# Score chunks of four heads at most, multiplied in turn in two row groups of 64

**Trace summary.** How to read it: one execution, slowest core, us unless ns; L and a number is a source line. 1 busy time by engine, 2 the same in 40 slices (tenths; PEclk the granted TensorE clock), 3 DMA queues, 4 the chain that set the end, 5 groups by cost and what they waited for, 6 DMA issues and landing times.

```text
span 1355.8 us, 34201 instructions
## 1 busy us (share of the span) xinstructions
PE 1237.9 (91%) x11635; PEld 1026.8 (76%) x11636; DVE 895.0 (66%) x2612; ACT 571.7 (42%) x1165; POOL 260.1 (19%) x374
## 2 busy tenths in 40 slices
PE   4898999988789999999999999999996999999996
PEld 3777777777678888788887888888874777777784
DVE  4787767767656575665756666665564766777773
ACT  4565555555432242422424242422233555555552
POOL 5024334333320000000000000000023234333410
PEclk9999878878789999999999999999997999999998
DMA  9334324324443031120311313100112122222210
GB/s 306 121 127 144 124 87 141 123 88 151 167 169 96 31 102 54 55 93 31 99 58 61 94 63 93 32 31 32 52 47 74 54 78 77 74 75 79 78 37 24
DMA packets 81590, 119.32 MB, mean 88 GB/s; under 512 B 27229, under 2 KB 49645, under 8 KB 79468
## 3 DMA queue, kind: packets, MB, share of 16 engines
q1 hardware_dynamic: 63740, 60.97, 14.6%
q0 software_dynamic: 12592, 48.00, 10.8%
q10 hardware_dynamic: 5184, 9.44, 1.8%
HBM read 64.46 MB, written 47.19 MB: 82 GB/s over the span
## 4 chain that ended last, share of the span: by engine, by line
PE 81%; DVE 7%; issue 6%; SPq 2%; ACT 2%; DMA 1%; POOL 0%; ACTq 0%; DVEq 0%; another core or an unknown queue 0%; POOLq 0%
PE bank L1714 28%; PE bank L1727 14%; PE bank L1541 7%; PE bank L1475 6%; PE bank L1397 5%; PE bank L1528 3%; PE bank L1460 3%; PE bank L1458 3%; PE bank L1417 3%; PE bank L1481 2%; PE bank L1552 1%; PE bank L1501 1%; PE bank L1539 1%; DVE bm L1051 1%; PE bank L1443 1%
## 5 line engine op out<-in xcount | busy, mean ns | idle before, releaser
L1714 PE MATMUL bank<-tiles,we 128*128 128x256 f16 x3456 | 414.9, 273 | 9.8 <-issue 8.8
L1714 PEld LDWEIGHTS bank<-tiles,we 128*128 128x128 f16 x3456 | 336.0, 98 | 59.2 <-issue 19.6
L915 ACT ACTIVATE tiles<-bank 128x256 f32<-128x256 f32 x288 | 110.5, 384 | 361.0 <-PE bank L1714 350.1
L1327 DVE SCALAR_TENSOR_TENSOR tiles<-bank,tiles 128x256 f32<-128x256 f32 x288 | 122.0, 423 | 181.8 <-ACT tiles L915 180.6
L1727 PE MATMUL bank<-we,tiles 128*128 128x256 f16 x1728 | 231.1, 273 | 6.2 <-DVE tiles L1331 5.3
L1727 PEld LDWEIGHTS bank<-we,tiles 128*128 128x128 f16 x1728 | 162.8, 98 | 39.1 <-DVE tiles L1331 16.7
L1051 DVE TENSOR_REDUCE bm<-bank 128x4 bf16<-128x308 f32 x256 | 116.9, 475 | 89.1 <-PE bank L1460 64.2
L1475 PE MATMUL bank<-qT,kbd 128*128 128x256 f16 x960 | 164.4, 292 | 2.1 <-issue 1.1
L456 DVE TENSOR_TENSOR pr<-pr 128x512 f16<-128x512 f32 x160 | 108.5, 682 | 31.9 <-ACT pr L777 30.4
L1333 DVE TENSOR_TENSOR tiles<-tiles 128x256 f16<-128x256 f32 x288 | 122.6, 426 | 9.8
L1475 PEld LDWEIGHTS bank<-qT,kbd 128*128 128x128 f16 x960 | 98.0, 104 | 23.3 <-issue 2.6
(11 more groups left out here) (189 smaller groups left out, 1682.3 us busy)
## 6 DMA issues: line engine op xcount, KB each, us to landing
expert_out<-zeros SPq DMA_DIRECT2D x16, 896.0 KB
tiles<-expert_in SPq DMA_DIRECT2D x37, 256.0 KB, 2.7
wes<-in_guT POOLq DMA_DIRECT2D x9, 1024.0 KB, 5.2
expert_out<-tiles ACTq DMA_DIRECT2D x36, 256.0 KB, 2.0
pr<-in_guT POOLq DMA_DIRECT2D x7, 1024.0 KB
yg<-in_dnT POOLq DMA_DIRECT2D x7, 1024.0 KB
xin<-in_x SPq DMA_DIRECT2D x16, 256.0 KB
xb<-in_x SPq DMA_DIRECT2D x16, 256.0 KB, 2.9
```

The source lines that it names most:

```text
L915: act.activation(ge[:, fc % 2], bank[1 + fc % 3][:, 0:S], ACT.Gelu, scale=INV).then_inc(s.gelu, 1)
L1327: dve.scalar_tensor_tensor(a32[:, fc % 2], bank[1 + fc % 3][:, S:2 * S], INV, ge[:, fc % 2], ALU.mult, ALU.mult).then_inc(s.product, 1)
L1714: last = pe.matmul(bank[1 + fc % 3][:, half * S:(half + 1) * S], gate_up[:, par, c, i, col:col + P], xT[:, j, c], start=n == 0, stop=n == 5)
```

**Old kernel.**

- time, median of 3 runs: 1359.1 us (1356.18 to 1359.79)
- the profiled execution: 1357.35 us, its span 1355.8 us
- TensorE matmul busy: 1237.9 us, 91%
- TensorE weight load busy: 1026.8 us, 76%
- VectorE busy: 895.0 us, 66%
- ScalarE busy: 571.7 us, 42%
- mean granted TensorE clock: 0.947
- the chain that ended last: TensorE 81%, VectorE 7%, issue 6%

**Computes.**

```python
x = x + tanh(g_xattn[0]) * cross_attention_0(layernorm(x), ctx, mask0)   # 16 heads, 77 keys
x = x + tanh(g_ffn[0])   * mixture_of_8_experts_top2(layernorm(x))
x = x + tanh(g_xattn[1]) * cross_attention_1(layernorm(x), ctx, mask1)
x = x + tanh(g_ffn[1])   * real(ifft(fft(layernorm(x)) @ w_freq)) + ...

def cross_attention(h, ctx, mask):
    q, k, v = heads(h @ Wq), heads(ctx @ Wk), heads(ctx @ Wv)
    p = softmax(where(mask, -1e9, q @ k.T) / 4)
    return (p @ v) @ Wo + bo
```

**Patch.** The keys' chunks now start at columns 0, 128, 360, 488 and 244 of the 616. Chunks 0 and 1 hold keys of heads 0 to 3 alone (channel rows 0 to 63), 2 and 3 keys of heads 4 to 7 alone (rows 64 to 127); the fifth, the rest, spans both, and owns columns 256 to 359. The rests of both halves c form group 0. Of each half the two lower and the two upper chunks form a group each; lower and upper products, of 64 rows, are issued in turn, each group into two banks of its own (4 and 5, 6 and 7, 2 and 3, 4 and 5). The mask products come first there and start the sums. The order of the work in a step changes on TensorE, ScalarE and VectorE.

```diff
--- before.py
+++ after.py
@@ -45,9 +45,11 @@
 GP = 2 * H // 4
 ROWS = HC * S2
 ROUTE = 5
-CHUNKS = (0, P, 2 * P, 3 * P, ROWS - P)
+REST = 4
+CHUNKS = (0, P, ROWS - 2 * P, ROWS - P, (ROWS - P) // 2)
 NCH = len(CHUNKS)
 GS = KC * NCH // 2
+GROUPS = (((0, REST), (1, REST)), ((0, 0), (0, 1)), ((0, 2), (0, 3)), ((1, 0), (1, 1)), ((1, 2), (1, 3)))
 NW = 8
 PASSES = ((0, 0), (0, 1), (1, 0))
 POOL_LOW = ()
@@ -68,13 +70,13 @@
 
 def head_pieces():
 
-    done, found = 0, []
+    found = []
     for j, start in enumerate(CHUNKS):
+        first, end = (2 * P, ROWS - 2 * P) if j == REST else (start, start + P)
         for hh in range(HC):
-            r0, r1 = max(start, done, hh * S2), min(start + P, (hh + 1) * S2)
+            r0, r1 = max(first, hh * S2), min(end, (hh + 1) * S2)
             if r0 < r1:
                 found.append((j, hh, r0 - start, r0 - hh * S2, r1 - r0))
-        done = start + P
     return found
 
 
@@ -160,9 +162,10 @@
-        bank = [ctx.enter_context(nc.psum_tensor(f"bank{i}", [P, 512], F32)) for i in range(8)]
+        banks = [ctx.enter_context(nc.psum_tensor(f"bank{i}", [P, 2, 512], F32)) for i in range(4)]
+        bank = [banks[i // 2][:, i % 2] for i in range(8)]
         b_t, b_proj, b_small = bank[0], bank[1], bank[2]
-        b_s, b_top, b_pv = bank[3:5], bank[5], bank[6:8]
+        b_top, b_pv = bank[5], bank[6:8]
         b_f = bank[3:6]
 
 
@@ -441,6 +444,18 @@
             return (src[0:S2].rearrange("p (b h d) -> p b h d", b=2, h=H),
                     vall[:, b0:b0 + 2, 0], vall[:, b0:b0 + 2, 1])
 
+        def score_place(g, j):
+
+            if g == 0:
+                return bank[3][:, j * S:(j + 1) * S]
+            return banks[(0, 2, 3, 1, 2)[g]][:, j, 0:S]
+
+        def score_group(g):
+
+            if g == 0:
+                return bank[3].rearrange("p (j n) -> p j n", j=2)
+            return banks[(0, 2, 3, 1, 2)[g]][:, :, 0:S]
+
         def low_done(b, g):
 
             mine = [k for k in range(GS) if (k in POOL_LOW) == (g in POOL_LOW)]
@@ -773,8 +788,10 @@
                 if not (isinstance(b.n, int) and b.n < 1):
                     act.wait_ge(s.weighted_values, b.n * GS + (g + 1 - GS))
                 slot = (b.par + g) % 2
-                act.activation(pr32[:, slot], b_s[slot][:], ACT.Exp, scale=ROOT)
-                act.activation(pr[:, g, 0], b_s[slot][:], ACT.Exp, scale=ROOT).then_inc(s.weights, 1)
+                act.activation(pr32[:, slot].rearrange("p (j n) -> p j n", j=2), score_group(g),
+                               ACT.Exp, scale=ROOT)
+                act.activation(pr[:, g, 0].rearrange("p (j n) -> p j n", j=2), score_group(g),
+                               ACT.Exp, scale=ROOT).then_inc(s.weights, 1)
 
             def bulk_high(layer, n):
 
@@ -812,10 +829,11 @@
                     a_hi(pv)
                 expo(b, 0)
                 expo(b, 1)
+                expo(b, 2)
                 if front:
                     h_hi(nx)
-                expo(b, 2)
                 expo(b, 3)
+                expo(b, 4)
                 if front:
                     q_hi(nx)
                 if tail:
@@ -824,7 +842,6 @@
                     v_spread(nx, 0)
                 if tail:
                     tail_out(pv)
-                expo(b, 4)
                 if pre:
                     h_norm(b.after(2))
                 if front:
@@ -1161,21 +1178,19 @@
                     renorm(pv)
                 if pre:
                     pre_stats(b.after(2))
+                w_low(b, 3)
+                w_low(b, 4)
                 if front:
                     q_low(nx)
                     maxima(nx, 0)
                     maxima(nx, 1)
                     maxima(nx, 2)
                     maxima(nx, 3)
-                w_low(b, 3)
-                if front:
-                    maxima(nx, 4)
                 if pre:
                     pre_norm(b.after(2))
                 if front:
+                    maxima(nx, 4)
                     maxima(nx, 5)
-                w_low(b, 4)
-                if front:
                     maxima(nx, 6)
                     maxima(nx, 7)
                 if tail:
@@ -1467,33 +1482,51 @@
                                         bm[:, t], identb[:])
                 last.then_inc(s.mask_turned, 1)
 
-            def scores(b, g):
-
-                def keys(j):
-                    c, start = (2 * g + j) // NCH, CHUNKS[(2 * g + j) % NCH]
+            def score_keys(b, ki, c, chunk):
+
+                flat = kbd[:, b.par, ki, c].rearrange("p h k -> p (h k)")[:, CHUNKS[chunk]:CHUNKS[chunk] + P]
+                return flat if chunk == REST else flat[chunk // 2 * 64:chunk // 2 * 64 + 64]
+
+            def masked(g, j, start):
+
+                c, chunk = GROUPS[g][j]
+                first = c * ROWS + CHUNKS[chunk]
+                keys = mhead[:].rearrange("p h k -> p (h k)")[:, first:first + P]
+                return pe.matmul(score_place(g, j), keys, mrhs[:], start=start, stop=not start)
+
+            def scores_rest(b):
+
+                pe.wait_ge(s.queries_low, b.n + 1)
+                pe.wait_ge(s_kbd[b.par], 16 * HC * (b.half + 1))
+                for j in range(2):
+                    c = GROUPS[0][j][0]
                     for n, (ki, qi) in enumerate(PASSES):
-                        pe.matmul(b_s[(b.par + g) % 2][:, j * S:(j + 1) * S],
-                                  kbd[:, b.par, ki, c].rearrange("p h k -> p (h k)")[:, start:start + P],
-                                  qT[:, b.par, qi, c], start=n == 0, stop=False)
-
-                def masked(j):
-                    c, start = (2 * g + j) // NCH, CHUNKS[(2 * g + j) % NCH]
-                    return pe.matmul(b_s[(b.par + g) % 2][:, j * S:(j + 1) * S],
-                                     mhead[:].rearrange("p h k -> p (h k)")[
-                                         :, c * ROWS + start:c * ROWS + start + P],
-                                     mrhs[:], start=False, stop=True)
-
-                if g == 0:
-                    pe.wait_ge(s.queries_low, b.n + 1)
-                    pe.wait_ge(s_kbd[b.par], 16 * HC * (b.half + 1))
-                if g >= 2:
-                    pe.wait_ge(s.weights, b.n * GS + (g - 1))
+                        pe.matmul(score_place(0, j), score_keys(b, ki, c, REST), qT[:, b.par, qi, c],
+                                  start=n == 0, stop=False)
+                    if j == 0:
+                        pe.wait_ge(s.mask_ready, b.n + 1)
+                    last = masked(0, j, False)
+                last.then_inc(s.scores, 1)
+
+            def scores(b, c):
+
+                g = 1 + 2 * c
+                if c == 0:
+                    if isinstance(b.i, int) and b.i == 0:
+                        pe.wait_ge(s.bulk_low, NU * (b.layer + 1))
+                else:
+                    pe.wait_ge(s.weights, b.n * GS + 2)
                 for j in range(2):
-                    keys(j)
-                    if g == 0 and j == 0:
-                        pe.wait_ge(s.mask_ready, b.n + 1)
-                    last = masked(j)
-                last.then_inc(s.scores, 1)
+                    for u in range(2):
+                        masked(g + u, j, True)
+                for j in range(2):
+                    for n, (ki, qi) in enumerate(PASSES):
+                        for u in range(2):
+                            rows64 = slice(u * 64, (u + 1) * 64)
+                            last = pe.matmul(score_place(g + u, j), score_keys(b, ki, c, 2 * u + j),
+                                             qT[rows64, b.par, qi, c], start=False, stop=n == 2)
+                            if j == 1 and n == 2:
+                                last.then_inc(s.scores, 1)
 
             def spread(b, c):
 
@@ -1507,18 +1540,15 @@
                 if g == 0:
                     if not (isinstance(b.n, int) and b.n < 1):
                         pe.wait_ge(s.attended, b.n)
-                    pe.wait_ge(s.values_spread, KC * b.n + 1)
-                    if isinstance(b.i, int) and b.i == 0:
-                        pe.wait_ge(s.bulk_low, NU * (b.layer + 1))
+                    pe.wait_ge(s.values_spread, KC * b.n + 2)
+                    pe.wait_ge(s.weights, b.n * GS + 3)
                     flat = zeros[:].rearrange("p t n -> p (t n)")[:, P:P + H * (DH + 1)].bitcast(F16)
                     for t in range(QT):
                         pe.matmul(b_pv[t][:, 0:H * (DH + 1)], flat[:, 0:P], flat[:, 0:H * (DH + 1)],
                                   start=True, stop=False)
-                if 2 * g <= NCH < 2 * g + 2:
-                    pe.wait_ge(s.values_spread, KC * b.n + 2)
                 pe.wait_ge(*low_done(b, g))
                 for j in range(2):
-                    c, chunk = (2 * g + j) // NCH, (2 * g + j) % NCH
+                    c, chunk = GROUPS[g][j]
                     mine = [n for n in range(NPC) if PIECES[n][0] == chunk]
                     n0, n1 = mine[0], mine[-1] + 1
```

(29 more changed lines are left out.)

**Estimate beforehand.** The prediction took TensorE as most often setting the attention steps' time: pairs save 1.3 us a step, less 0.5 us for the new order, so 0.8 x 32 = 26 us and 1359 - 26 = 1333 us, range 1302 to 1372.

**After the run.** Run time went up by 2.0%.

The change takes 1384.39 us (median of 8 runs, 1381.65 to 1389.62) where the kernel before, timed beside it, takes 1358.08 us: a ratio of 1.020 with an interval of 1.018 to 1.022. It is slower by 26 us. In the experiments, on two chips, the kernel before takes 1348 to 1350 us; timed again there, the change takes 1383.4 us, a ratio of 1.025 (1.021 to 1.029). Experiments are compared by these ratios, and with the change on those chips.

What follows compares the result with a forecast made beforehand.

Steps and rivals of the forecast that it cites:

- Two products of 64 rows in two row groups: Key products in attention steps: 24 now fill 64 rows each, alternating between array halves and banks; both of a pair stream together.
- The saving: TensorE's key products: twelve pairs instead of 24 single ones save 12 x 0.11 = 1.3 us a step, 42 us over 32 steps.
- the 0.5 us a step for all that the new order costs: Taken off each step for score products saved where lost, two residues ahead of query residue and maxima, and late top scores.
- 0.8 of the 1.3 us saved: Part of each attention step's TensorE saving expected to reach the end: 0.8 x 32 = 26 us.
- TensorE as the bound of the step: Attention steps: TensorE most often sets the time, busy 90% of a layer 0 stretch and 93% of a layer 1 stretch.
- discount the score products there: Behind mid-step the chain runs through ScalarE and VectorE, back on TensorE at 249.1 us; a score product saved there is lost.
- The gate on the top scores: Scores occupy the top scores' banks, so top scores start only behind the last exponential; part of the 0.5 us a step.
- The strongest way to end slower that the prediction named: Late top scores and maxima, fewer value products between: TensorE waits 1.5 to 2 us more a step, layer 1 clock low; near 1385 us.

**Why the prediction was wrong.**

**What was right.** Two products of 64 rows in two row groups do run at the same time: twelve pass in 0.76 us in the chain, where twelve whole ones take 12 x 0.11 = 1.32 us. The Trainium skill, TensorEngine Tiling (Array Packing), under Theoretical Speedup, has up to twice the speed for a contraction of 64 or fewer; by this trace it is 1.32 / 0.76 = 1.7. The saving was put too high: a pair takes 0.76 / 6 = 0.13 us and not 0.11, and each block of twelve also makes the product behind it start 0.1 us later (0.21 us in the chain instead of 0.11). That gives 2 x (1.32 - 0.86) = 0.9 us a step and not 1.3.

**The step that failed is the 0.5 us a step for all that the new order costs, so that 0.8 of the 1.3 us saved would reach the end.** It took TensorE as the bound of the step. But in the kernel before a second chain, over VectorE, was as long as TensorE's. The two part at the output projection. In layer 1 TensorE comes to the first top score of the next sequence, in the mean, 8.7 us behind the turning of the attention rows ahead of the projection. Over VectorE the residual (the attention result added to x) starts 3.6 us behind the turning, and statistics, root and the rest up to the query residue (the low part of the next queries, behind which the maxima of the top scores stand) take 5.1 us more, 8.7 us too. In the change, 0.5 us a step saved on TensorE alone behind the parting brought nothing, and work added on VectorE there lengthened the step. The prediction itself read from layer 0 of the kernel before that the chain lay on ScalarE and VectorE between 244 and 249 us, and it used this only to discount the score products there. Instead of getting 0.8 us shorter, a step in the middle of a layer got 1.4 to 1.5 us longer.

**The main cause of the measured loss is the new order of the work, which lengthens the path over output projection, residual and VectorE to the maxima by more than the pairs give back.** With the pairing undone and all else kept, the kernel took 1394.85 us where before takes 1347.7: the rearrangement costs 47 us, and the pairs bring back only 11 of them. Two parts of the order are shown by runs.

First, VectorE writes the residues (low parts) of the weights of the last two score groups, 1.26 us, ahead of the query residue. The query residue moves 1.0 to 1.1 us later behind the residual, and with it the eight maxima behind it, on which the next mask waits. Moving only these two residues back between the maxima brought 11 us (1383.4 to 1372.2), 15 by the traces. In these the attention steps got 22 us shorter by it (9.7 us in layer 0 and 12.1 us in layer 1, from the first turning to the last), and 7 us were lost again outside them. Putting this order, with the earlier fifth exponential that it needs, into the kernel before made that 29 us slower. The prediction named this order and charged 0.5 us a step for it together with the shared banks; in the change it adds 1.0 to 1.1 us between residual and query residue, of which 0.3 to 0.5 come back behind.

Second, more score work now stands between the turning and the output projection, whose result starts VectorE's chain: 4 mask products and 12 key products, 1.75 us when they are whole, where it was one group of 8 products, 0.9 us. With VectorE's order put back and the pairing undone the kernel took 1388.5 us, 39 above before, and the stretch from turning to residual was the only part of a step that grew by more than 0.1 us, by 1.1 us in layer 0 and 0.8 in layer 1. The pairs, 1.2 us with their mask products, take back most of this: with VectorE's order put back and the pairs kept, 0.25 and 0.4 us of it are left. In the change itself the stretch grew by 0.7 and 0.8 us; in layer 1 half of this goes when VectorE's order is put back and the granted clock is 1.00 throughout. Leaving 8 of the paired products out ahead of the projection brought 7 us (1376.9 us); leaving the same 8 out behind it brought nothing (1384.5 us). So TensorE work saved behind the projection is time that the step does not need.

**The gate on the top scores was no cause.** The prediction feared that top scores, kept from their banks until the last exponential, would start too late. Freed of it, with VectorE's order of the change, the kernel took 1385.3 us, no better.

**The strongest way to end slower that the prediction named** (top scores and maxima started late, with fewer value products between them, and the clock of layer 1 low; near 1385 us) came true in its outline: TensorE waits for the maxima, and the clock in layer 1 drops, though to 0.93 and not to the 0.84 of layer 0. That its time was met is in part luck. The maxima were late because of the residues ahead of them and not because the top scores were. Fewer value products between the maxima was not the reason either, as the stretch from query residue to mask became shorter, by 0.3 to 0.5 us. And the score work ahead of the projection was not in it.

**What stays open.** With VectorE's order put back a step in the middle of a layer is only 0.05 to 0.25 us longer than before, yet the kernel is still 23 us slower by its ratio, and 18 us by its trace (1367.4 against 1349.1 us). Of these 18, about 5 lie in layer 0 between its first turning and its last, 2 in the first twelve steps of layer 1, 6 in its last three (18.3, 18.3 and 17.3 us instead of 17.2, 17.2 and 13.9), 4 between the layers and 1 at the end. Which part of the rearrangement causes those outside the middle of the layers was not tried alone, nor were the new chunks and banks alone.

**What to carry to other kernels.**

Before counting a saving on the busiest engine, lay the chain over the other engines beside it, from the same start to the same end: here both took about 8.7 us, and the saving on one was worth about a third of its size. When a faster form needs other banks and another order, price the order by itself, product by product ahead of each hand-over; it cost 47 us here against 11 us gained. Work that nobody waits for yet, such as a residue for a later product, belongs behind the work on which the next hand-over waits.

**What the hardware showed that was not expected.**

In layer 1 of the change the waits came together with a lower clock. Of the eleven steps between 1086 and 1311 us four took 21.4 to 21.7 us, with a granted clock of 0.84 to 0.92, and the other seven 19.2 to 20.2, five of them at 1.00. Three neighbouring stretches around the start of such a step (stretch and length, then busy us and count of TensorE's matmuls, its weight loads, VectorE, ScalarE and GpSimd, then granted clock, DMA share and GB/s):

```profile
1145.00:1148.40 3.40, 2.07 (x17) 1.46 (x17) 2.45 (x7) 0.88 (x2) 0.00 (x0) 0.90 0.14 39
1148.40:1151.60 3.20, 3.20 (x23) 2.22 (x21) 2.10 (x8) 1.57 (x3) 0.00 (x0) 0.57 0.27 91
1151.60:1160.00 8.40, 7.57 (x88) 6.03 (x85) 5.70 (x17) 6.18 (x13) 2.69 (x5) 1.00 0.27 78
```

In the first TensorE is idle 1.3 us of 3.4, 0.95 us of it in one wait for the maxima; in the second the granted clock is 0.57, near the lower of its two levels, just where the turning and the pairs ahead of the output projection stand; then it is full again. With VectorE's order put back the stretch from 1120.2 to 1139.6 us, one step, shows a clock of 1.00:

```profile
1120.20:1139.60 19.40, 16.83 (x186) 12.41 (x186) 14.02 (x41) 10.31 (x22) 7.01 (x11) 1.00 0.26 79
```

Not every such wait was followed by a lower clock. The one of 1.04 us at 1181.14 was not (clock 1.00 from 1181.1 to 1186 us), and the kernel before with VectorE's new order had a wait of 1.53 us in each step of that stretch and a clock of 1.00 from 1080 to 1300 us. So the rows show that both came together in the change and do not give a rule for it. The pairs were worth more where the clock stayed up: with VectorE's order put back, and a clock of 1.00 in layer 1 with and without them, they were worth 6.7 us there (284.3 against 291.0 us from the first turning to the last); in the change, with 0.95 against 0.98, they were worth 1.9 us (296.4 against 298.3). How much of this difference is the clock's, no run here separates.

Going over from 128-row to 64-row products and back is not free either: in the chain the first product behind the block of pairs ahead of the output projection takes 0.21 us instead of 0.11, and there are two such blocks in a step. The Trainium skill, TensorEngine Tiling (Array Packing), under Key Properties, says that changing the tiling mode drains the engine; the 0.1 us agrees with that. With the pairing undone the same product takes 0.11 us behind the same twelve at 128 rows, so the 0.1 us comes with the 64-row products; no run here takes it apart further.
